# Graph layer on one core: the node stage's router links moved closer, choices in other batches, row dispatch woven between the inverse roots

### What is the reference?

```python
xn = _layernorm(x, axis=-1)
x = x + gnn(xn, src, dst, ...) + mix(xn)      # gnn ends with the part below
x = x + ffn(_layernorm(x, axis=-1))
# end of gnn, per node (agg: segment sum over edges, 8 blocks of 128 used)
S = agg[:, :256] @ (W1_s / 16)
V = einsum('nmi,mc->nci', agg[:, 256:1024].reshape(n, 256, 3), W1_v) / 16
S = (softplus(S) - log 2) @ (W2_s / sqrt(128))
V = einsum('nci,cd->ndi', V, W2_v) / sqrt(128)
# ffn: eight experts, two for each node
logits = xf @ gate_w + router_gamma
rw, sel = top_k(softmax(logits), 2)
out = sum over the two chosen experts of rw * (gam[e] * (xf @ expert_w[e] + expert_b[e]) + bet[e])
```

### What does the change do?

The reach of the router's pipeline is shortened: ScalarE takes `inverse_std` one iteration after the tile's sums instead of two and `copy_xT` two instead of four, TensorE transposes the normalised rows and makes the logits two iterations behind (before three and five), and VectorE reads the logits two behind (before five). Choices are made for 4, 3, 2 and 1 tiles (before 3, 3, 2, 2), their places one iteration later. The weights are split in the iterations 1 to 4, 6, 7, 9 and 10 (before 2 to 9). GpSimd normalises the tiles 0, 2, 4 and 6, VectorE the others; after each inverse root from tile 6 on, the stores of the tile six back are issued (`DISPATCH_FROM`): tile 0 after root 6, tile 3 after root 9; before, all came after the last root. The PSUM banks of the small products move accordingly.

```diff
--- before.py
+++ after.py
@@ -288,8 +288,8 @@
         picked = c4(2 * NB * X8).rearrange("p (k t e) -> p k t e", k=2, t=NB)
...
         cmp_at = c4.at
-        cmp_a = c4(3 * X8 * X8).rearrange("p (t a b) -> p t a b", a=X8, b=X8)
-        cmp_b = c4(3 * X8 * X8).rearrange("p (t a b) -> p t a b", a=X8, b=X8)
+        cmp_a = c4(4 * X8 * X8).rearrange("p (t a b) -> p t a b", a=X8, b=X8)
+        cmp_b = c4(4 * X8 * X8).rearrange("p (t a b) -> p t a b", a=X8, b=X8)
         st1 = c4(16)[:, 0:NB]
@@ -300,7 +300,7 @@
         slot_no, slot_pos, slot_e, slot_a, slot_b = [c4(SLOTS) for _ in range(5)]
...
         slot_x = RR[:, cmp_at:cmp_at + SLOTS * X8].rearrange("p (s e) -> p s e", e=X8)
-        assert SLOTS * X8 <= 6 * X8 * X8
+        assert SLOTS * X8 <= 8 * X8 * X8
         slot_word = c4(SLOTS).bitcast(I32)
@@ -393,7 +393,7 @@
         g_psum, x1_ready = sem("gnn_psum"), sem("x1_ready")
...
         rstd2_ready = sem("rstd2_ready")
-        xf_even, xf_odd, xfT_psum = sem("xf_even_ready"), sem("xf_odd_ready"), sem("xfT_psum")
+        xf_pool, xf_dve, xfT_psum = sem("xf_by_pool"), sem("xf_by_dve"), sem("xfT_psum")
         xT_copied = sem("xT_copied")
@@ -418,10 +418,18 @@
...
         quads = [(t, min(4, NB - t)) for t in range(0, NB, 4)]
-        batches = [(0, 3), (3, 3), (6, 2), (8, 2)]
-        PLACED = [2 + 6, 5 + 6, 7 + 6, 9 + 6]
-        place_bank = (0, 1, 4, 5)
-        NODE_STEPS = PLACED[-1] + 1
+        batches = [(0, 4), (4, 3), (7, 2), (9, 1)]
+        CHOSEN = [t0 + n + 1 for t0, n in batches]
+        NODE_STEPS = CHOSEN[-1] + 2
+        SPLIT_AT = (1, 2, 3, 4, 6, 7, 9, 10)
+        POOL_ROWS = (0, 2, 4, 6)
+        DISPATCH_FROM = 6
+
+        def row_ready(t):
+
+            if t in POOL_ROWS:
+                return xf_pool, POOL_ROWS.index(t) + 1
+            return xf_dve, t + 1 - len([u for u in POOL_ROWS if u < t])
@@ -641,11 +649,11 @@
                 step(g.tensor_tensor(w, w, var_eps[0:NT, t:t + 1], ALU.mult))
...
                 g.tensor_tensor(r, r, w, ALU.mult).then_inc(rstd2_ready, 1)
-                if t % 2 == 0:
+                if t in POOL_ROWS:
...
                     g.tensor_scalar(XF[0:NT, t, :], X[0:NT, t, :], aggr[0:NT, t, 0:1], r, ALU.subtract, ALU.mult)\
-                        .then_inc(xf_even, 1)
+                        .then_inc(xf_pool, 1)
@@ -661,24 +669,24 @@
                        allow_small_or_imprecise_dtypes=True)
...
-            def dispatch(b):
-
-                t0, n = batches[b]
-                pool.wait_ge(rows_ready, b + 1)
-                for t in range(t0, t0 + n):
-                    pool.wait_ge(xf_odd if t % 2 else xf_even, t // 2 + 1)
-                    for k in range(2):
-                        g.indirect_dma_start(out=xs_dram,
-                                             out_offset=bass.IndirectOffsetOnAxis(ap=xrow[:, k, t:t + 1], axis=0),
-                                             in_=XF[:, t, :], in_offset=None).then_inc(dispatched, 16)
+            def dispatch(t):
+
+                pool.wait_ge(rows_ready, [b for b, (t0, n) in enumerate(batches) if t0 <= t < t0 + n][0] + 1)
+                pool.wait_ge(*row_ready(t))
+                for k in range(2):
+                    g.indirect_dma_start(out=xs_dram,
+                                         out_offset=bass.IndirectOffsetOnAxis(ap=xrow[:, k, t:t + 1], axis=0),
+                                         in_=XF[:, t, :], in_offset=None).then_inc(dispatched, 16)
...
             fill_tables()
+            pool.wait_ge(regions_blank, 16 * X8)
             for t in range(NB):
                 inverse_root(t)
-            pool.wait_ge(regions_blank, 16 * X8)
-            for b in range(len(batches)):
-                dispatch(b)
+                if t >= DISPATCH_FROM:
+                    dispatch(t - DISPATCH_FROM)
+            for t in range(NB - DISPATCH_FROM, NB):
+                dispatch(t)
@@ -876,17 +884,17 @@
             act.wait_ge(summed, NCOL)
...
-            for t in range(NB + 4):
+            for t in range(NB + 2):
                 if t + 1 < NB:
...
                     ssp_part(t)
-                if 2 <= t < NB + 2:
-                    inverse_std(t - 2)
-                if t >= 4:
-                    copy_xT(t - 4)
-                if 2 <= t < X8 + 2:
-                    split_high(t - 2)
+                if t >= 2:
+                    copy_xT(t - 2)
+                if 1 <= t < NB + 1:
+                    inverse_std(t - 1)
+                if t in SPLIT_AT:
+                    split_high(SPLIT_AT.index(t))
@@ -1338,10 +1346,10 @@
                 step(v.bn_aggr(aggr[0:NT, t, :], stats[0:NT, t, :]))
...
-            def normal2_odd(t):
+            def normal2(t):
                 dve.wait_ge(rstd2_ready, t + 1)
                 v.tensor_scalar(XF[0:NT, t, :], X[0:NT, t, :], aggr[0:NT, t, 0:1], rstd[0:NT, t:t + 1], ALU.subtract,
-                                ALU.mult).then_inc(xf_odd, 1)
+                                ALU.mult).then_inc(xf_dve, 1)
@@ -1389,14 +1397,14 @@
                 ts = slice(t0, t0 + n)
...
                 step(v.tensor_tensor(place[0:NT, ts, :],
-                                     PS[0:NT, place_bank[b], 0:n * X8].rearrange("p (t e) -> p t e", t=n),
+                                     PS[0:NT, 7, 0:n * X8].rearrange("p (t e) -> p t e", t=n),
                                      region0[0:NT, :].unsqueeze(1).to_broadcast([NT, n, X8]), ALU.add))
...
                 dve.wait_ge(total_psum, 1)
-                step(v.tensor_copy(etot, PS[:, place_bank[-2], 0:X8]))
+                step(v.tensor_copy(etot, PS[:, 0, 0:X8]))
                 step(v.tensor_scalar(ints[:, 0:X8], etot, float(P - 1), None, ALU.add))
@@ -1474,21 +1482,20 @@
...
             for t in range(NODE_STEPS):
+                if 1 <= t < NB + 1 and t - 1 not in POOL_ROWS:
+                    normal2(t - 1)
+                if 2 <= t < NB + 2:
+                    read_logits(t - 2)
+                if t - 1 in CHOSEN:
+                    places(CHOSEN.index(t - 1))
                 if t + 1 < NB:
                     activate(t + 1)
-                if 5 <= t < NB + 5:
-                    read_logits(t - 5)
                 if t < NB:
                     add_gnn(t)
-                if 2 <= t < NB + 2 and t % 2:
-                    normal2_odd(t - 2)
-                for b, (t0, n) in enumerate(batches):
-                    if t == t0 + n - 1 + 5:
-                        choose(b)
-                    if t == PLACED[b]:
-                        places(b)
-                if 2 <= t < X8 + 2:
-                    split_low(t - 2)
+                if t in CHOSEN:
+                    choose(CHOSEN.index(t))
+                if t in SPLIT_AT:
+                    split_low(SPLIT_AT.index(t))
             slot_tables()
@@ -1724,6 +1731,8 @@
                 if t >= 2:
...
                     pe.wait_ge(v1_ready, t - 1)
+                if t >= 4:
+                    pe.wait_ge(logit_read, t - 3)
                 for k in range(2):
@@ -1743,17 +1752,19 @@
                 last.then_inc(g_psum, 1)
...
             def transpose_xf(t):
-                pe.wait_ge(xf_odd if t % 2 else xf_even, t // 2 + 1)
+                pe.wait_ge(*row_ready(t))
                 if t:
                     pe.wait_ge(xT_copied, t)
+                if t in CHOSEN:
+                    pe.wait_ge(rows_ready, CHOSEN.index(t) + 1)
                 for k in range(KD):
...
                 pe.wait_ge(xT_copied, t + 1)
-                pe.wait_ge(s_ready, min(t + 5, NB))
-                pe.wait_ge(v1_ready, min(t + 5, NB))
+                pe.wait_ge(s_ready, min(t + 3, NB))
+                pe.wait_ge(v1_ready, min(t + 3, NB))
                 if t >= 2:
@@ -1765,15 +1776,17 @@
             def earlier_choices(b):
...
                 pe.wait_ge(sel_ready, b + 1)
+                if b:
+                    pe.wait_ge(rows_ready, b)
+                pe.wait_ge(xT_copied, min(CHOSEN[b], NB))
+                chosen, passed = [x[0:NT, t0:t0 + n, :].rearrange("p t e -> p (t e)") for x in (sel, cum)]
+                te.matmul(PS[0:NT, 7, 0:n * X8], ltri[0:NT, 0:NT], chosen, start=True, stop=False)
+                te.matmul(PS[0:NT, 7, 0:n * X8], ones[0:NT, 0:NT], passed, start=False, stop=True)\
+                    .then_inc(place_psum, 1)
+
+            def expert_totals():
                 pe.wait_ge(aT_ready, NB)
-                chosen, passed = [x[0:NT, t0:t0 + n, :].rearrange("p t e -> p (t e)") for x in (sel, cum)]
-                te.matmul(PS[0:NT, place_bank[b], 0:n * X8], ltri[0:NT, 0:NT], chosen, start=True, stop=False)
-                te.matmul(PS[0:NT, place_bank[b], 0:n * X8], ones[0:NT, 0:NT], passed, start=False, stop=True)\
-                    .then_inc(place_psum, 1)
-                if b == len(batches) - 1:
-                    pe.wait_ge(rows_ready, b)
```

(17 more changed lines are left out.)

### What does the profiler show before the change?

The page is one execution under the profiler, slowest core; times in us unless marked ns, Lnnn a source line. Parts: engine busy times, 40 slices in busy tenths (PEclk is TensorE's granted clock), DMA queues, the critical chain, the costliest instruction groups (busy, mean ns, idle before and its releaser), DMA issues.

```text
span 1578.6 us, 16599 instructions
## 1 busy us (share of the span) xinstructions
PE 1358.3 (86%) x4422; PEld 751.9 (48%) x4422; DVE 1144.7 (73%) x2151; ACT 826.9 (52%) x1756; POOL 954.3 (60%) x864
## 2 busy tenths in 40 slices
PE   5998378989887998845999999999999999974993
PEld 3444356556554665522444444444444443664881
DVE  6986156656565656736999999999999999594225
ACT  2221065556464665614767676767666666571330
POOL 3005335666665666656788888888878885146215
PEclk9999689999998999977999999999999999985995
DMA  9773324444446754468888888888888888415446
GB/s 319 274 281 149 117 104 164 182 176 170 183 169 256 263 203 178 171 235 303 298 299 293 302 290 308 291 300 288 310 289 299 294 280 189 156 58 187 160 141 205
DMA packets 105888, 360.43 MB, mean 228 GB/s; under 512 B 16967, under 2 KB 17755, under 8 KB 94404
## 3 DMA queue, kind: packets, MB, share of 16 engines
q0 software_dynamic: 62512, 208.06, 38.6%
q1 hardware_dynamic: 43284, 151.31, 25.6%
HBM read 227.18 MB, written 132.13 MB: 228 GB/s over the span
## 4 chain that ended last, share of the span: by engine, by line
PE 68%; DVE 9%; issue 6%; POOL 5%; ACT 4%; DMA 4%; another core or an unknown queue 3%; SPq 0%; POOLq 0%; DVEq 0%; ACTq 0%
PE PS L1700 18%; PE PS L1705 17%; PE PS L1658 14%; PE PS L1817 5%; POOL RR L631 2%; PE PS L1616 2%; PE PS L1604 2%; PE PS L1537 2%; PE PS L1595 2%; PE PS L1624 2%; DMA RR<-node_table,RR 1%; PE PS L1656 1%; PE PS L1625 1%; POOL expert_inputs L671 1%
## 5 line engine op out<-in xcount | busy, mean ns | idle before, releaser
L631 POOL DMA_INDIRECT RR<-node_table,RR x352 | 499.8, 1420 | 131.0 <-issue 100.3
L823 ACT ACTIVATE RR<-RR 128x256 f32<-128x256 f32 x1056 | 431.0, 495 | 228.2 <-PE PS L1705 197.1
L617 POOL DMA_INDIRECT edge_records<-RR x316 | 312.9, 990 | 208.6 <-issue 79.9
L1700 PE MATMUL PS<-RR 128*125 128x512 f32 x704 | 322.5, 601 | 51.9 <-DVE RR L1276 38.9
L1705 PE MATMUL PS<-RR 128*125 128x512 f32 x704 | 316.5, 592 | 0.0
L1146 DVE TENSOR_TENSOR RR<-PS,RR 128x512 f32<-128x512 f32 x237 | 162.8, 688 | 171.2 <-PE PS L1658 111.8
L1700 PEld LDWEIGHTS PS<-RR 128*125 128x125 f32 x704 | 126.4, 189 | 240.6 <-issue 240.5
L1705 PEld LDWEIGHTS PS<-RR 128*125 128x125 f32 x704 | 132.1, 188 | 170.0 <-issue 170.0
L1276 DVE TENSOR_TENSOR RR<-RR 128x1536 f32<-128x1536 f32 x88 | 154.0, 1750 | 0.0
L1658 PE MATMUL PS<-wf_high,h_high 128*128 128x512 f32 x316 | 145.7, 461 | 1.3 <-issue 1.1
L1658 PE MATMUL PS<-wf_low,h_high 128*128 128x512 f32 x316 | 129.0, 408 | 0.0
(11 more groups left out here) (295 smaller groups left out, 1873.7 us busy)
## 6 DMA issues: line engine op xcount, KB each, us to landing
RR<-edge_records SPq DMA_DIRECT2D x88, 1040.0 KB
expert_inputs<-RR SPq DMA_DIRECT2D x8, 2560.0 KB, 13.1
RR<-in_L_ffn_beta_w SPq DMA_DIRECT2D x8, 1024.0 KB
expert_w_raw<-in_L_ffn_expert_w SPq DMA_DIRECT2D x8, 1024.0 KB, 7.7
expert_outputs<-RR SPq DMA_DIRECT2D x27, 256.0 KB
edge_records<-RR POOLq DMA_INDIRECT x352
RR<-node_table,RR POOLq DMA_INDIRECT x352
RR<-in_edge_attr POOLq DMA_DIRECT2D x1, 3120.0 KB, 15.0
```

What stands on the lines that cost most here:

```text
L617: g.indirect_dma_start(out=rec_dram, out_offset=place, in_=ST[:, j, :], in_offset=None).then_inc(scattered[c], 16)
L631: g.indirect_dma_start(out=GB[:, q % GBS, t, 1:5, :].rearrange("p k n -> p (k n)"), out_offset=None, in_=tab_dram, in_offset=bass.Indirect ...
L823: last = a.activation(MB[:, q % MBS, t, k:k + 5:4, :], GB[:, q % GBS, t, 0:k + 3:k + 2, :], ACT.Copy, scale=RB[:, q % RBS, t, 4 * C + k:4 ...
L1700: te.matmul(PS[0:NT, b, :], OH[:, q % OHS, t, 0:NT], GB[:, q % GBS, t, 1:5, :].rearrange("p k n -> p (k n)"), start=(t == 0), stop=(t == T ...
```

### What were the times without the change?

| what | value |
|---|---|
| time, median of 3 | 1577.22 us (1576.39 to 1580.05) |
| profiled execution, its own time | 1580.34 us |
| its span | 1578.6 us |
| busy: TensorE / VectorE / ScalarE / GpSimd | 1358.3 / 1144.7 / 826.9 / 954.3 us |
| node stage in this span | from 1361.5 us to about 1446 us |
| last row transfer landed | 1446.28 us |

### Did it help?

The edit cost 0.61% of the run time.

The changed kernel takes 1588.27 us where the kernel before takes 1579.61 us (medians of 17 runs each, side by side): a ratio of 1.0061, 95% interval 1.0043 to 1.0079, so it is 0.6% slower, or 9.6 us by the ratio (the two medians lie 8.7 us apart).

What follows compares the result with a forecast made beforehand. ScalarE and VectorE in step bound the steady iterations, GpSimd's 20 stores behind the last root the end. The last root 11 us later, less 7.6 us from the stores, made 3.4 us slower: 1580.5 us, range 1573 to 1587.

Steps and rivals of the forecast that it cites:

- a new wait of ScalarE for the variance of the same iteration: ScalarE's deviation waits for VectorE's variance, made after that iteration's softplus; an iteration grows by about 1.5 us, to 6.3.
- The step that failed: GpSimd's last inverse root, at the end of the node stage: forecast at about 1430, 11 us later.
- eight longer iterations: ScalarE and VectorE loop: about 1.5 us more per iteration, 12 us over eight iterations.
- where ScalarE splits no weights: Iterations without a weight split on ScalarE: some 3 of the 12 us come back.
- The root beside the split: GpSimd's root follows straight on the variance, while VectorE splits weights; the last one too: about 2 us more.
- The gain of the stores: GpSimd's tail: six stores issued between the roots of tiles 6 to 9, 14 remain (17.7 us); worth 7.6 us.
- The strongest way to the other side: VectorE's work list already holds back late iterations, hiding ScalarE's wait: last root only 3 us later, kernel about 1573 us.

### Why was the prediction wrong in size, and what the change did?

The prediction had the direction and two of its mechanisms right: a new wait of ScalarE for the variance of the same iteration, against six stores of rows that leave the tail. It forecast 3.3 us slower, 1580.5 us from a base of 1577.2; measured were 1588.27 against 1579.61 us, a ratio of 1.0061 (1.0043 to 1.0079), or 9.6 us.

- **The main cause.** ScalarE now takes the deviation of tile t-1 in the iteration in which VectorE makes its variance, and VectorE makes it only after that iteration's softplus. The two engines, which had worked side by side, now follow one another. In the kernel before, with this one step moved and nothing else, ScalarE waited 2.15 us in a steady iteration, the last root came 15.0 us later and the kernel took 1.0068 (1.0039 to 1.0097) of its time. In the changed kernel with all rows normalised by VectorE, which takes GpSimd's normalisation out of the way, the steady iteration kept its 6.50 us and the softplus of tile 9 still came 14.1 of the 17.8 us later.
- **The step that failed: the last root was put 11 us later, it came 15.5 us later** (72.9 against 57.4 us after the last addition of the edge stage). The 11 us were 12 for eight longer iterations, less 3 where ScalarE splits no weights, plus 2 for a root beside a split. The first two, 9 us together, measured 17.8, the growth up to the softplus of tile 9; that is the term that was far too small. One steady iteration, forecast to grow from 4.72 to 6.3 us, grew to 6.50. The growth was laid on all eight iterations as if each had taken 4.72 before; the first three had taken 3.44, 4.25 and 4.24, because ScalarE had no split or no copy of transposed rows there, and grew by 2.3 to 3.1 us. And a second hold, which the prediction did not price, came with the shortened link to TensorE: GpSimd's root (1.7 us beside a split) and its 2.1 us normalisation now stand in front of TensorE's transposes, and these in front of ScalarE's copy and of the mixing of the next sums. One iteration took 8.24 us. The last took 6.70 us though ScalarE splits nothing in it, so of the 3 us that were to come back only 1.6 did. With all rows normalised by VectorE these two took 7.51 and 3.75 us, and the softplus of tile 9 came 3.7 us earlier.
- **The root beside the split was priced where it cost nothing new.** The forecast added about 2 us for the first tiny step of the last root. That step did take 1.62 us, where 0.2 is usual, but it had taken 1.82 us beside a split in the kernel before too. From the variance of tile 9 to the end of its root were 3.8 us before and 3.1 after, so this term was -0.8 us and not +2. In the roots of tiles 1 to 4 and 6 the step did grow, from 0.2 to 1.7 us, and for tiles 2, 4 and 6, which GpSimd normalises, it lengthened the hold of the rows.
- **The gain of the stores was sized rightly but the tail was not.** Six stores left it, 7.6 us. But of the 14 that remained one was issued beside a weight split of VectorE, which now runs that late, and took 3.00 us and not 0.96: 19.7 us and not 17.7. With that the sum closes: 15.5 - 7.6 + 2.0 = 9.9 us, and the first gather of the expert stage starts 9.9 us later.
- **The strongest way to the other side** (VectorE's own list already held back the late iterations, so that the wait hides in it) was a small part of the truth: the softplus of tile 9 came 17.8 us later and its variance 16.2, so VectorE's list hid 1.5 us. With it the last root adds up: 17.8 - 1.5 - 0.8 = 15.5 us.

Three holds stand side by side in the changed loop, and each hides behind the next. With the wait filled by the weight split, the last store came 0.4 us earlier; with the rows normalised by VectorE, 2.3 us; with both, 7.2 us, and the steady iteration fell from 6.50 to 5.71 us, where VectorE waited for the roots held up beside its splits. These figures are read from one execution each, and two executions differed by 1.5 us without an edit: the first figure is below that, the last well above. The times are less clear: with both edits the kernel took 1.0033 (1.0011 to 1.0054) of before, the changed kernel 1.0061 (1.0043 to 1.0079). So the variance wait is shown to be enough for the loss in the kernel before, and to carry most of it in the changed kernel once the rows are out of the way; as the changed kernel stands, no one hold gives the loss back alone.

The part meant to pay did pay. With the stores not woven the changed kernel took 1.0121 of before, its last store 19.0 us later than in the kernel before; weaving gives 7.5 us of that back, and 1.5 us arose in that execution ahead of where the first woven store would stand, beside a lower granted clock of TensorE. In the kernel before, weaving alone gave nothing (1.0006, 0.9985 to 1.0028), since GpSimd stood 7.18 us waiting for the first places with its next roots behind that wait. In the changed kernel the first places were ready 47.2 us after the last addition of the edge stage and GpSimd came to them at 52.5 us, so the first woven store waited for nothing. With both edits the places were ready at 42.7 us and GpSimd came at 47.8. A loop of 6.50 us is not needed for weaving, then; what changed against the kernel before (places at 49.5, GpSimd at 42.6 us) is in part that the places come earlier. Whether the shorter links or the new batches bring them earlier no run separates.

What stays open: the kernel with all rows by VectorE was timed at 1.0015 of before (interval to 1.0030), although its node stage is 7.6 us longer. In its profiled execution everything from the last addition on took 8.3 us longer than in that of before, so the rest was not won behind the node stage. Before it lie the stages whose code is the same and whose length went from 1350.7 to 1369.5 us over the eight profiles; that they made the difference is not shown. Nor was the changed kernel run with the deviation alone put back by one iteration, which would price the variance wait there directly.

### What carries over to other kernels?

A step that is moved one iteration closer in a software pipeline is free only if what it waits for is made in an earlier iteration of the other engine's list: write down, for each engine, which iteration releases it, and where two lists release each other within one iteration, add their times and do not take the larger. Price such a loop iteration by iteration, since those at the ends may be shorter than the steady one. When one hold is removed and nothing moves, look for a second of the same length before the theory is given up; and a store woven into an in-order list early is also a wait placed in front of everything behind it.

### What did the runs show of the hardware?

- A 125x1 tensor_tensor of GpSimd took 0.19 us alone and 1.70 us when it was issued 0.6 us after a 128x2048 tensor_tensor of VectorE with both inputs in SBUF had begun. It ended with that instruction (1383.55 and 1383.50). The Trainium skill, page "SBUF — State Buffer", section "Who interferes with whom", says that a VectorE instruction with two SBUF inputs contends with a GpSimd instruction that reads SBUF. Its rule there calls the shared port pair, over which the two contend, an exclusive lock. The trace agrees: the small instruction ended when the large one did.
- The issue of an indirect store on GpSimd is held up beside that same kind of VectorE instruction, if the issue begins while that instruction runs. Nine stores in six profiles did: 2.73 and 3.00 us in the changed kernel, 2.90 and 1.84 with the stores woven into the kernel before, 2.85 with them not woven, 2.72 to 3.02 in the rest, against 0.96 to 1.1 us otherwise. Each ended 0.8 to 1.0 us after the VectorE instruction had. A store that began 0.01 us before a split (1407.57 against 1407.58) took 1.01 us. The same section of the Trainium skill infers that such a tensor_tensor leaves descriptor generation alone, as it takes only the read side; these stores were stretched, and the measurement decides. Which part of the issue is held up the runs don't separate.
- A longer wait of TensorE also cost clock. After it had stood nearly idle (0.04 of 3.40 us busy), the granted clock was 0.50 of full speed, the lower of its two levels (1.2 GHz of 2.4), from 1412.8 to 1418 us, and four mixing matmuls took 2.71 us; in a steady iteration of the kernel before, at full clock, they took 1.43. This fell on the last iteration of the changed kernel: from the transposes of tile 6 to the end of the mixing for tile 9 were 4.45 us at 0.50, and 2.36 us at 1.00 with all rows by VectorE. Over the stretch from 8 to 40 us after the last addition the mean granted clock was 1.00 in the kernel before, 0.89 in the changed one and 1.00 again with both edits. Busy time in two stretches of the changed kernel (stretch: us, PE, PEld, DVE, ACT, POOL busy with counts, PEclk, DMA share, GB/s):

```profile
1409.40:1412.80 3.40, 0.04 (x1) 0.04 (x1) 1.25 (x5) 2.40 (x7) 2.94 (x5) 0.85 0.12 46
1412.80:1416.50 3.70, 3.70 (x12) 2.83 (x13) 3.24 (x5) 0.88 (x3) 3.33 (x2) 0.50 0.21 73
```
